# Joining the degree phase, three graph convolutions and a table stage of a message-passing kernel: the layers in one unrolled phase, the last two count blocks group by group, a third buffer of converted counts

## The chip, the cores and the metric

The kernel runs on one core of a Trainium2 chip. Its time is the device time of one execution in microseconds (us). Before the change the median of three runs is 2385.99 us (2383.3 to 2393.5). The profiled execution, from which every duration below is read, took 2393.84 us, with a span of 2392.2 us from its first to its last instruction.

## The reference

3125 nodes with 128 features each, 53125 directed edges (25000 random ones in both directions, and a loop on every node), sorted by destination, with 32 features on each edge. Two blocks follow each other. The first normalises x, applies three graph convolutions and adds the result to x; the second runs three steps of message passing and adds again. The change lies in the first block and in what prepares the second:

```
def gcn_layer(x, W, b, src, dst, num_nodes):
    h = x @ W
    deg = zeros(num_nodes).at[dst].add(1.0) + 1.0
    dinv = rsqrt(deg)
    coef = dinv[src] * dinv[dst]
    agg = zeros_like(h).at[dst].add(h[src] * coef[:, None])
    agg = agg + h * (dinv * dinv)[:, None]
    return agg + b

h = maximum(layernorm(x), 0)
x1 = relu(gcn_layer(h, W1, b1)); x2 = relu(gcn_layer(x1, W2, b2))
x = x + gcn_layer(x2, W3, b3)
h = maximum(layernorm(x), 0)
# three times:
m   = mlp(concat(h[src], h[dst], edge_attr))
agg = segment_sum(m, dst)
h   = layernorm(h + mlp(concat(h, agg)))
# out = x + h
```

## The kernel before, in words

The nodes are padded to 3200, that is 25 blocks of 128, in 7 groups (six of four blocks, one of a single block). A first phase ("load") loads and normalises. A second ("count") turns the edge list into a dense matrix of counts: for each source block (25 of them) 128 x 3200 bytes in `counts`, the diagonal included, and a row `deg` of degrees.

**Degree phase** (lines 971 to 1025). TensorE turns the degree row, repeated on all 128 partitions, into columns with 25 transposes (L978). ScalarE takes the root group by group (L998), VectorE the reciprocal (L1019) and 25 diagonal matrices `dinv_diag` (L1021), which TensorE multiplies by ones (L990), so that `dinv` has 1/sqrt(deg) along the columns on every partition. ScalarE copies each group to SBUF (L1007), VectorE scales the node features by it (L1015). TensorE also folds some weights of the later message step (L981 to L986).

**Convolution phase** `gcn_dense` (lines 1033 to 1129), run three times by a loop, with a barrier of all engines, a branch and a clearing of the semaphores between layers. `rows_out(n)` multiplies four node blocks by the layer's weights in float32 (L1043). ScalarE and VectorE split the product into three bfloat16 parts (L1092, L1108, L1094, L1111). `convert` (L967) turns one block of counts from bytes to bfloat16 into one of two buffers, the even blocks on ScalarE, the odd ones on VectorE. For each source block TensorE then multiplies each of the three parts by the block's counts, one matmul for each of the 7 groups of columns, into banks 0 to 6 (L1055): 25 x 3 x 7 = 525 matmuls in a layer. The last four (block, part) pairs are run group by group instead (L1065), so that a group's sum is finished early; `counted` says so to VectorE, which multiplies it by `dinv` (L1125), ScalarE adds the bias and clips (L1101), VectorE scales again (L1120). Then the next layer begins.

Beside it GpSimd (`split_on_pool`) and SyncE (`split_on_sync`) split the edge features into three bfloat16 parts and write them to `edge_table`, in 5 rounds in each layer (15 in all, of which two repeat a round). They use the first 20 blocks of `x_nm` as their buffer.

**Table stage** `gcn_out` (lines 1199 to 1244). SyncE reloads the overwritten part of x from HBM (L1205), ScalarE adds the last bias (L1212), TensorE turns the sums to rows (L1224), VectorE adds them to x (L1234) and measures mean and variance (L439, L443), and a pipeline over the 7 groups normalises (L450), turns (L494, L418), multiplies by two message weights (L503) and writes two tables for the message steps (L457, L459, L429, L461, L477, L513, L516). `rounds` writes out its order: in round r each stage works on group r minus its own offset, and the stages stand in a fixed order on each engine.

**Message steps** (from L1288) follow, three of them, whose gathers of rows from HBM GpSimd issues (L1455). The change does not touch them.

## Time and profile before

| | |
|---|---|
| median of three runs | 2385.99 us |
| the profiled execution | 2393.84 us |
| its span | 2392.2 us |
| TensorE busy | 1893.8 us (79%) |
| GpSimd busy | 1402.9 us (59%) |
| VectorE busy | 1138.9 us (48%) |
| ScalarE busy | 740.6 us (31%) |
| mean granted clock of TensorE | 0.823 |

Read it by stages and not by the whole: the shares are averages over phases with different limits. In the rows further down PE is TensorE's matmuls, PEld its weight loads, DVE VectorE, ACT ScalarE, POOL GpSimd, SPq the DMAs that SyncE issues. A float32 matmul shows as two instructions with two weight loads, a transpose as one. The granted clock of 1.00 is 2.4 GHz, 0.50 is 1.2 GHz.

### The profile page before, as it was taken

How to read it: one execution, taken by the hardware profiler on the slowest of the kernel's cores; microseconds unless marked ns; L12 is line 12 of the kernel's file. 1: busy time of each engine (PE TensorE's matmuls, PEld its weight loads, DVE VectorE, ACT ScalarE, POOL GpSimd, SP SyncE). 2: the span in 40 equal slices, each digit the busy share in tenths (PEclk: the TensorE clock that was granted, in tenths of full speed). 3: DMA queues.
4: the chain of work that ended last, by engine and by line, in shares of the span. 5: the costliest groups of instructions: out<-in, count | busy, mean ns of one | idle time of the engine just before them, and what ended most of it. 6: DMA issues, size and time to landing. Idle time of an engine off the chain costs nothing. (4 is left out here: it accounts for less than half of the span.)

```text
span 2392.2 us, 45564 instructions
## 1 busy us (share of the span) xinstructions
PE 1893.8 (79%) x11104; PEld 1435.4 (60%) x11140; DVE 1138.9 (48%) x3594; ACT 740.6 (31%) x1405; POOL 1402.9 (59%) x1437
## 2 busy tenths in 40 slices
PE   1566579898966888788885888888886879988987
PEld 1333355454544677677674777777764667767776
DVE  6999943333343344444442344444443344444443
ACT  5766634444442122222221122222221111111111
POOL 0333323232306777777773777777773777777774
PEclk9988989898987888987986788888786687787776
DMA  2000024242415545554542455555452455555542
GB/s 58 0 0 0 0 71 106 71 105 66 110 47 137 126 124 131 136 130 121 135 123 74 123 130 130 130 131 129 125 135 61 128 125 125 125 125 124 125 125 59
DMA packets 234042, 240.75 MB, mean 101 GB/s; under 512 B 77906, under 2 KB 199068, under 8 KB 233988
## 3 DMA queue, kind: packets, MB, share of 16 engines
q1 hardware_dynamic: 194052, 158.25, 24.9%
q0 software_dynamic: 39936, 81.87, 15.0%
q8 instruction: 23, 0.38, 0.1%
q14 instruction: 31, 0.25, 0.0%
HBM read 202.31 MB, written 37.66 MB: 100 GB/s over the span
## 5 line engine op out<-in xcount | busy, mean ns | idle before, releaser
L1455 POOL DMA_INDIRECT shared<-src_table,idx x1248 | 1186.2, 950 | 449.3 <-issue 340.5
L1504 ACT ACTIVATE shared<-bank,b_col 128x512 f32<-128x512 f32 x312 | 214.3, 687 | 888.5 <-PE bank L1595 885.6
L1595 PE MATMUL bank<-ident,shared 128*128 128x128 f32 x1248 | 287.7, 326 | 207.0 <-DMA shared<-src_table,idx 205.3
L1614 PEld LDWEIGHTS bank<-shared 128*128 128x128 f32 x2496 | 410.3, 248 | 27.7 <-issue 13.6
L1604 PE MATMUL bank<-w,shared 128*128 128x128 f32 x2496 | 426.1, 326 | 0.0
L1614 PE MATMUL bank<-shared 128*128 128x39 f32 x2496 | 404.3, 324 | 19.7 <-DVE shared L1330 13.7
L1595 PEld LDWEIGHTS bank<-ident,shared 128*128 128x128 f32 x1248 | 193.9, 164 | 357.1 <-DMA shared<-src_table,idx 279.3
L1604 PEld LDWEIGHTS bank<-w,shared 128*128 128x128 f32 x2496 | 388.3, 237 | 0.0
L1330 DVE TENSOR_TENSOR shared<-bank,b_neg 128x512 f32<-128x512 f32 x312 | 215.2, 690 | 244.1 <-PE bank L1604 242.4
L1055 PE MATMUL bank<-h_nm,wide 128*128 128x512 bf16 (+1 forms) x1458 | 294.8, 361 | 7.0 <-ACT h_nm L967 5.5
L1588 PE MATMUL bank<-shared,w1c_pair 96*128 96x512 bf16 x624 | 227.4, 452 | 37.0 <-DMA shared<-edge_table 37.0
L1293 DVE COPY idx<-src_sb 128x4 int32 (+1 forms) x312 | 60.1, 195 | 377.7 <-PE bank L1595 352.3
L1055 PEld LDWEIGHTS bank<-h_nm,wide 128*128 128x128 bf16 x1491 | 139.3, 99 | 159.0 <-issue 14.1
L917 POOL TENSOR_TENSOR shared<-shared,h_nm 128x275 int32 x104 | 84.2, 809 | 212.9 <-ACT h_nm L894 212.9
L825 DVE TENSOR_SCALAR wide<-key_iota,key,key_value 128x550 bf16<-128x550 int16 x416 | 192.2, 482 | 1.8 <-PEq L856 1.3
L967 DVE CAST h_nm<-shared 128x3200 bf16<-128x3200 uint8 x36 | 76.4, 2122 | 191.5 <-PE bank L1055 191.5
L967 ACT ACTIVATE h_nm<-shared 128x3200 bf16<-128x3200 uint8 x39 | 111.9, 2869 | 130.2 <-PE bank L1055 130.2
L931 POOL CAST x_nm<-x_nm 128x1024 bf16<-128x1024 f32 x15 | 15.7, 1044 | 222.1 <-DMA x_nm<-in_edge_q 222.1
L1592 PE MATMUL bank<-shared 117*128 117x512 bf16 x312 | 139.8, 448 | 0.0
L873 PE MATMUL bank<-wide,part_left 128*128 128x275 bf16 x832 | 133.7, 311 | 0.0
L1316 DVE TENSOR_SCALAR shared<-shared,win_node 117x512 bf16<-117x512 int16 x312 | 115.7, 371 | 28.4 <-DMA shared<-dst_short 28.3
L867 PE MATMUL bank<-part_left,ones_b 128*128 128x39 bf16 x416 | 29.0, 187 | 113.3 <-DVE part_left L829 112.9
(205 smaller groups left out, 1895.0 us busy)
## 6 DMA issues: line engine op xcount, KB each, us to landing
shared<-edge_table SPq DMA_DIRECT2D x312, 192.0 KB
shared<-dst_short SPq DMA_DIRECT2D x312, 117.0 KB
shared<-src_table,idx POOLq DMA_INDIRECT x1248, 2.5
edge_table<-x_nm SPq DMA_DIRECT2D x120, 128.0 KB, 2.4
shared<-dst_table SPq DMA_DIRECT2D x312, 29.2 KB
x_nm<-in_edge_q SPq DMA_DIRECT2D x15, 512.0 KB, 3.6
edge_table<-x_nm SPq DMA_DIRECT2D x120, 64.0 KB, 1.9
dst_table<-shared SPq DMA_DIRECT2D x47, 96.0 KB
```

The costliest lines, as they stand in the source:

```text
L825: dve.tensor_scalar(key_onehot[:, k % 2, t, 0:KEYS], key_iota[:, 0:KEYS], key[:, at], key_value[:, at], ALU.is_equal, ALU.mult)
L873: last = pe.matmul(sums[k % 2][:, h, :], src_onehot[:, k % 2, t, :], key_onehot[:, k % 2, t, h * HALF:(h + 1) * HALF], start=(t == 0), sto ...
L967: ins = eng.activation(to, frm, ACT.Copy) if act else eng.tensor_copy(to, frm)
L1055: last = pe.matmul(bank[m][:, 0:ng * P], parts[:, s, part, :], counts_bf[:, s % 2, cols(g, ng)], start=(s == 0 and part == 0), stop=False)
L1330: dve.tensor_tensor(group(r2[:, k, :]), group(y[k % 2][:, :]), b2_neg[:, :].unsqueeze(1).to_broadcast([P, TPC, P]), ALU.max).then_inc(relu ...
L1455: pool.indirect_dma_start(out=rows[:, j, :], out_offset=None, in_=src_old, in_offset=bass.IndirectOffsetOnAxis(ap=idx[:, j:j + 1].bitcast( ...
L1504: act.activation(r1[:, k % 2, :], z[k % 2][:, :], ACT.Relu, bias=b1_col[:, 0:1]).then_inc(relu1_done, 1)
L1588: pe.matmul(z[k % 2][:, :], w1c_pair[:, half, :], edge_in[:, k, half * CHUNK:(half + 1) * CHUNK], start=(half == 0), stop=False)
L1592: pe.matmul(z[k % 2][:, :], dst_win[:, k, :], onehot_t[:, k, :], start=False, stop=False)
L1595: ins = pe.matmul(z[k % 2][:, t * P:(t + 1) * P], rows[:, k * TPC + t, :], ident[:, :], start=False, stop=(t == TPC - 1), is_transpose=True)
L1604: ins = pe.matmul(y[k % 2][:, t * P:(t + 1) * P], r1[:, k % 2, t * P:(t + 1) * P], w2[:, :], start=True, stop=True)
L1614: ins = pe.matmul(acc[k % 2][:, 0:WIN], r2[:, k, t * P:(t + 1) * P], onehot[:, k, t, :], start=(t == 0), stop=(t == TPC - 1))
```

## The change

Five edits are made together.

- **Degree phase.** The 25 transposes become 25 matmuls whose stationary operand is one partition of `deg` (1 x 128) and whose moving operand is a single one, so that the degrees land in 25 columns of one bank. One root and one reciprocal serve all 25. One transpose turns the 128 x 25 result to 25 x 128 rows, ScalarE copies them, and 25 matmuls with a repeated column of the identity spread them. The diagonal matrices are gone. The conversions of count blocks 0 and 1 are moved into this phase, ahead of ScalarE's root and VectorE's reciprocal.
- **One phase.** The three layers are written out one after another in one phase, and the table stage follows in the same phase. Engines are ordered by semaphores alone (`evacuated` and `scaled` are new). `rows_out(l+1, 0)` stands in the middle of layer l's last blocks.
- **Last blocks.** The last two count blocks, all three parts of each, run group by group: six matmuls for each group instead of four. All earlier blocks are `streamed`. `rows_out(l, n+1)` now comes behind block 4n, where it stood ahead of it.
- **Third buffer.** A third converted block lies in the memory of four former tiles, now one tile `prep`.
- **Table stage.** The last bias is a row added to x by GpSimd ahead of the stage, in place of a pass of ScalarE. VectorE's last seven evacuations are the first entry of each of its rounds. x is reloaded as soon as the edge features are split, in 13 rounds. The pipeline's banks 4, 5 and 6 become 1, 2 and 3. One weight load (`b3g_row`) is added to the load phase.

```diff
-        WEIGHT_LOADS = 2 * LAYERS + 22
+        WEIGHT_LOADS = 2 * LAYERS + 23
...
+                          (b3g_row[:, :], row(b_gcn[LAYERS - 1], P)), (g_col[:, :], col(ln_g)), (be_col[:, :], col(ln_b))]
...
-                for n, (b, nb) in enumerate(GROUPS):
-                    for t in range(nb):
-                        last = pe.transpose(bank[n][:, t * P:(t + 1) * P], deg[:, cols(b + t, 1)], ident[:, :])
-                    last.then_inc(pe_done, 1)
+                for b in range(BLOCKS):
+                    last = pe.matmul(bank[0][:, b:b + 1], deg[0:1, cols(b, 1)], ones[0:1, 0:1], start=True, stop=True)
+                last.then_inc(columns_done, 1)
+                pe.transpose(bank[7][:, 0:P], w3[:, :], ident[:, :]).then_inc(turned, 1)
+                pe.wait_ge(inverted, 1)
+                pe.transpose(bank[6][0:BLOCKS, P:2 * P], dinv_nm[:, 0:BLOCKS], ident[:, :]).then_inc(pe_done, 1)
+                pe.wait_ge(spread, 1)
...
-                        last = pe.matmul(bank[n][:, t * P:(t + 1) * P], ones[:, :], dinv_diag[:, b + t, :],
+                        last = pe.matmul(bank[n][:, t * P:(t + 1) * P], ident[0:BLOCKS, b + t:b + t + 1].to_broadcast([BLOCKS, P]),
+                                         dinv_rows[:, :], start=True, stop=True)
...
+                def streamed(l, s):
+                    block_here(l, s)
+                    for part in range(3):
+                        ready(l, s, part)
+                        for m in range(NG):
+                            if l >= 1 and s == 0 and part == 0:
+                                pe.wait_ge(evacuated, (l - 1) * NG + m + 1)
+                            last = product(l, s, part, m)
+                    last.then_inc(block_used, 1)
+
+                def final(l):
+                    for s in range(STREAMED, BLOCKS):
+                        block_here(l, s)
+                    for m in range(NG):
+                        for s in range(STREAMED, BLOCKS):
+                            for part in range(3):
+                                if m == 0:
+                                    ready(l, s, part)
+                                last = product(l, s, part, m)
+                        last.then_inc(counted, 1)
+                        if m == 2 and l + 1 < LAYERS:
+                            rows_out(l + 1, 0)
+
+                rows_out(0, 0)
+                for l in range(LAYERS):
+                    for s in range(STREAMED):
+                        streamed(l, s)
+                        if s % GB == 0 and s // GB + 1 < NG:
+                            rows_out(l, s // GB + 1)
+                    final(l)
...
+                    if l + 1 < LAYERS:
+                        evacuate(l, 0)
+                        evacuate(l, 1)
+                        scale(l, 0)
+                        evacuate(l, 2)
+                        scale(l, 1)
+                        evacuate(l, 3)
+                        left_part(l + 1, 0)
+                        scale(l, 2)
+                        evacuate(l, 4)
+                        third_part(l + 1, 0)
+                        scale(l, 3)
+                        evacuate(l, 5)
+                        scale(l, 4)
+                        evacuate(l, 6)
+                        scale(l, 5)
+                        scale(l, 6)
...
+                def last_sums(n, b, nb):
+                    evacuate(LAYERS - 1, n)
...
+                nodes_on_dve(nodes, dve, (1, add_sums), first=[(0, last_sums)])
```

What this does to the order of instructions, at three places. TensorE in the degree phase, before (the waits in brackets are semaphores; `bank` is PSUM, a 128x1 output is a matmul of one column):

```order
L978 MATMUL bank<-ident,deg 128x128 x25
L981 MATMUL bank<-ident,w 128x128
L983 MATMUL bank<-u1b,part_left 128x128 [waits columns_ready]
L985 MATMUL bank<-b_col,u1b 128x1 [waits columns_ready]
L986 MATMUL bank<-b_col,w3u1b 128x1
L990 MATMUL bank<-h_nm,ones 128x128 [waits keys_ready]
L990 MATMUL bank<-h_nm,ones 128x128 x3
L990 MATMUL bank<-h_nm,ones 128x128 [waits keys_ready]
```

And after:

```order
L990 MATMUL bank<-ones,deg 128x1 x25
L992 MATMUL bank<-ident,w 128x128
L994 MATMUL bank<-ident,part_left 25x128 [waits inverted]
L998 MATMUL bank<-part_left,ident 128x128 [waits spread]
L998 MATMUL bank<-part_left,ident 128x128 x3
L1003 MATMUL bank<-u1b,part_left 128x128 [waits columns_ready]
L998 MATMUL bank<-part_left,ident 128x128 x12
L1006 MATMUL bank<-b_col,u1b 128x1 [waits columns_ready]
L1007 MATMUL bank<-b_col,w3u1b 128x1
L998 MATMUL bank<-part_left,ident 128x128 x9
```

The chain that ran group by group (transpose, root, reciprocal, diagonals) is now one chain for all groups, and TensorE waits twice in its middle, for `inverted` and for `spread`.

TensorE at the end of a layer, before (`h_nm` holds the two buffers of counts, `wide` the parts; L365 and L1131 are the end of the phase, its barrier and the branch back):

```order
L1055 MATMUL bank<-h_nm,wide 128x512 x6
L1055 MATMUL bank<-h_nm,wide 128x128
L1065 MATMUL bank<-h_nm,wide 128x512 [waits block_ready0,relu2_done]
L1065 MATMUL bank<-h_nm,wide 128x512 x23
L1065 MATMUL bank<-h_nm,wide 128x128 x4
L365 UNCONDITIONAL_BRANCH
L1131 UNCONDITIONAL_BRANCH [waits barrier_Pool_Activation_PE_DVE_SP_release]
```

And after, from the third group of layer 1's last blocks into layer 2 (`prep` is the third buffer):

```order
L1073 MATMUL bank<-prep,wide 128x512 x3
L1073 MATMUL bank<-h_nm,wide 128x512 x3
L1054 MATMUL bank<-wg,h_fm 128x128 [waits y_done,scaled]
L1054 MATMUL bank<-wg,h_fm 128x128 x3
...
L1073 MATMUL bank<-prep,wide 128x128 x3
L1073 MATMUL bank<-h_nm,wide 128x128 x3
L1073 MATMUL bank<-h_nm,wide 128x512 [waits evacuated,relu1_done,block_ready1]
L1073 MATMUL bank<-h_nm,wide 128x512 [waits evacuated] x5
L1073 MATMUL bank<-h_nm,wide 128x128 [waits evacuated]
L1073 MATMUL bank<-h_nm,wide 128x512 [waits relu1_done]
L1054 MATMUL bank<-wg,h_fm 128x128 [waits y_done,scaled]
```

No barrier stands between the layers any more. Instead the first seven matmuls of the new layer wait one by one for VectorE to have emptied their bank, behind the first weight product of that layer.

VectorE at the same place, after (L1189 empties a bank, L1195 scales, L1177 and L1183 are the first and the last part of the next layer's first group, L979 converts a block):

```order
L1189 TENSOR_TENSOR h_fm<-bank,dinv 128x512 [waits counted]
L1177 TENSOR_TENSOR part_left<-bank,wide 128x512 [waits relu1_done]
L1195 TENSOR_TENSOR h_fm<-h_fm,dinv 128x512 [waits relued]
L1189 TENSOR_TENSOR h_fm<-bank,dinv 128x512 [waits counted]
L1183 TENSOR_TENSOR wide<-part_left,wide 128x4x128 [waits relu1_done]
L1195 TENSOR_TENSOR h_fm<-h_fm,dinv 128x512 [waits relued]
L1189 TENSOR_TENSOR h_fm<-bank,dinv 128x512 [waits counted]
L1195 TENSOR_TENSOR h_fm<-h_fm,dinv 128x512 [waits relued]
L1189 TENSOR_TENSOR h_fm<-bank,dinv 128x128 [waits counted]
L1195 TENSOR_TENSOR h_fm<-h_fm,dinv 128x512 [waits relued]
L1195 TENSOR_TENSOR h_fm<-h_fm,dinv 128x128 [waits relued]
L979 CAST h_nm<-shared 128x3200 [waits counted]
```

The evacuations of groups 5 and 6, for which TensorE waits, stand behind two operations of the next layer's split and behind scalings.

## Rows read from the trace of the kernel before

**Rows 1.** Busy time in stretches of the span: convolutions, message steps; columns PE to POOL, PEclk, DMA.
```profile
321.90:683.70 361.80, 333.47 (x1689) 169.08 (x1725) 126.62 (x120) 148.02 (x104) 117.28 (x60) 0.94 0.35 87
734.80:2392.20 1657.40, 1368.22 (x7908) 1137.12 (x7908) 696.29 (x2355) 359.56 (x772) 1186.16 (x1248) 0.78 0.48 121
```
**Rows 2.** The page's costliest groups: busy, mean ns | idle before, releaser.
```profile
L1455 POOL DMA_INDIRECT shared<-src_table,idx x1248 | 1186.2, 950 | 449.3 <-issue 340.5
```
**Rows 3.** Timeline of the load phase: start, duration (us), engine, line.
```profile
20.82 0.43 SPq L565 DMA_DIRECT2D be_col<-in_ln_b  x1
24.08 0.22 DVE L663 CAST w1c_parts<-w1c 96x128 bf16<-96x128 f32 x1 [1.69 <-DMA be_col<-in_ln_b]
```
**Rows 4.** Timeline of the degree phase.
```profile
304.57 5.37 PE L978 MATMUL bank<-ident,deg 128*128 128x128 f32 x25 [3.11 <-PEq L369]
311.27 0.38 PE L985 MATMUL bank<-b_col,u1b 128*128 128x1 f32 x2 [0.37 <-ACT w3u1b L1002]
311.74 5.83 PE L990 MATMUL bank<-h_nm,ones 128*128 128x128 f32 x50
315.80 3.89 DVE L1015 TENSOR_TENSOR h_fm<-h_fm,dinv 128x512 f32<-128x512 f32 x7
```
**Rows 5.** Timeline: float32 matmuls in the message steps.
```profile
754.39 1.06 PE L1604 MATMUL bank<-w,shared 128*128 128x128 f32 x8
764.19 3.47 PE L1614 MATMUL bank<-shared 128*128 128x39 f32 x16
```
**Rows 6.** Timeline of the first layer's start.
```profile
321.92 2.07 PE L1043 MATMUL bank<-wg,h_fm 128*128 x8 [4.36 <-issue]
324.02 0.60 ACT L1092 ACTIVATE wide<-bank 128x512 bf16<-128x512 f32 x1 [2.39 <-PE bank L1043]
329.29 15.95 PE L1055 MATMUL bank<-h_nm,wide 128*128 128x512 bf16 x70 [1.82 <-ACT h_nm L967]
```
**Rows 7.** Busy time in stretches: each layer's first sums, then 92 us of layer 1.
```profile
329.29:333.57 4.28, 4.28 (x11) 1.63 (x11) 0.02 (x1) 0.00 (x0) 4.03 (x3) 0.51 0.54 124
450.84:456.48 5.64, 5.64 (x16) 2.12 (x15) 1.98 (x1) 0.00 (x0) 4.83 (x3) 0.51 0.57 133
572.70:575.79 3.09, 3.09 (x8) 1.13 (x8) 1.84 (x1) 0.00 (x0) 2.84 (x3) 0.50 0.60 137
334.00:426.00 92.00, 91.47 (x482) 45.87 (x490) 29.00 (x21) 37.30 (x22) 31.77 (x17) 1.00 0.42 102
```
**Rows 8.** Timeline from layer 1 to layer 2.
```profile
431.63 5.56 PE L1065 MATMUL bank<-h_nm,wide 128*128 128x512 bf16 x27 [0.35 <-ACT h_nm L967]
432.69 0.69 DVE L1125 TENSOR_TENSOR wide<-bank,dinv 128x512 f32<-128x512 f32 x1 [5.43 <-PE bank L1065]
450.84 11.42 PE L1055 MATMUL bank<-h_nm,wide 128*128 128x512 bf16 x44 [1.82 <-ACT h_nm L967]
```
**Rows 9.** Timeline from layer 2 to layer 3.
```profile
553.83 5.56 PE L1065 MATMUL bank<-h_nm,wide 128*128 128x512 bf16 x27 [0.35 <-ACT h_nm L967]
572.70 13.59 PE L1055 MATMUL bank<-h_nm,wide 128*128 128x512 bf16 x60 [1.82 <-ACT h_nm L967]
```
**Rows 10.** Timeline of ScalarE, VectorE and GpSimd in layer 1.
```profile
343.50 2.87 ACT L967 ACTIVATE h_nm<-shared 128x3200 bf16<-128x3200 uint8 x1 [0.96 <-PE bank L1055]
...
356.61 1.83 DVE L967 CAST h_nm<-shared 128x3200 bf16<-128x3200 uint8 x1 [6.64 <-PE bank L1055]
...
364.55 2.13 POOL L934 TENSOR_TENSOR x_nm<-x_nm 128x1024 f32<-128x1024 f32 x1
364.71 3.65 DVE L967 CAST h_nm<-shared 128x3200 bf16<-128x3200 uint8 x1 [4.29 <-PE bank L1055]
```
**Rows 11.** Timeline from layer 3 to the table stage's end.
```profile
674.51 5.56 PE L1065 MATMUL bank<-h_nm,wide 128*128 128x512 bf16 x27 [0.35 <-ACT h_nm L967]
692.65 0.69 DVE L1234 TENSOR_TENSOR x_nm<-x_nm,bank 128x512 f32<-128x512 f32 x1 [7.27 <-DMA x_nm<-in_x]
729.26 0.31 ACT L461 ACTIVATE shared<-shared 128x128 bf16<-128x128 f32 x1 [0.36 <-DVE shared L429]
```

More of the change, by code:

```diff
@@ L347, in gnn_program @@
         stats_begun = sem("stats_begun")
+        evacuated = sem("evacuated")
+        scaled = sem("scaled")
+        columns_done = sem("columns_done")
+        spread = sem("spread")
         feat_in = sem("feat_in")
@@ L401, in rounds, with nodes_on_dve @@
                         run(r - at, *GROUPS[r - at])
-        def nodes_on_dve(nodes, dve, *head):
+        def nodes_on_dve(nodes, dve, *head, first=()):
             def shift_of(n, b, nb):
@@ L502, in products @@
                     for t in range(nb):
-                        last = pe.matmul(bank[5 + half][:, t * P:(t + 1) * P], h_fm[:, cols(b + t, 1)],
+                        last = pe.matmul(bank[2 + half][:, t * P:(t + 1) * P], h_fm[:, cols(b + t, 1)],
                                          w1ab[:, half * P:(half + 1) * P], start=True, stop=True)
@@ L994, in _ @@
             @block.scalar
             def _(act):
[L996 to L998 removed]
+                convert(act, 0, True)
+                act.wait_ge(columns_done, 1)
+                act.activation(dinv_nm[:, :], bank[0][:, 0:BLOCKS], ACT.Sqrt, bias=1.0).then_inc(act_done, 1)
                 act.wait_ge(turned, 1)
@@ L1134, in gnn_program, with _ @@
+        with nc.If(sparse < 1):
+            with phase("gcn_dense") as block:
+                dense_layers(block)
+        with nc.Else():
+            with phase("features") as block:
+                @block.gpsimd
+                def _(pool):
+                    split_on_pool(pool)
+                @block.sync
+                def _(sp):
+                    split_on_sync(sp)
+            with nc.Fori(0, LAYERS) as layer:
                 with phase("gcn_table") as block:
```

390 lines of the change are left out of this document (215 added, 175 removed).

## The prediction, made before the changed kernel was run

> **What bounds the kernel now.** I read the busy time by stretches first, then the costliest groups, then the timeline wherever one phase gives way to the next. The message steps take 1657.4 us, 69% of the span, and there GpSimd's gathers set the pace: 1186.2 us busy and 449.3 idle before them, together 1635.5 [rows 1, 2]. The change leaves them alone, so I expect their time to stay. The convolutions take 361.8 us with TensorE busy for 333.5 [rows 1]; within a layer it is all but saturated (91.47 of 92 us at full clock, rows 7). So nothing is to be had inside a layer. The time lies where TensorE stands still: from 437.19 (431.63 + 5.56) to 450.84, from 559.39 to 572.70, and from 680.07 until VectorE's first addition at 692.65 [rows 8, 9, 11].
>
> **The change part by part.** The sum is made against the profiled execution, 2393.84 us, which lies 7.85 above the median of the runs; a difference is taken over to the median unchanged.
>
> *Load phase, +0.5.* One more weight load. An issue takes SyncE 0.43 us, and VectorE waits 1.69 us for the last load [rows 3], so it is paid in full, say 0.5; at least 0.
>
> *Degree phase, +3.9.* Before: from 304.57 to 319.69, 15.1 us [rows 4]. After, one chain. (a) 25 float32 matmuls of one column are 50 instructions, each with its own weight load of 128 columns. One-column instructions took 0.38/2 = 0.19 us alone and, of four in a row, about 0.12 each [rows 4]; 39 columns at low clock took 3.47/16 = 0.217 [rows 5]. That gives 6.0 to 10.9 us. TensorE comes from a barrier and then does little work for each instruction, so I take 9.5. (b) Root, reciprocal, transpose and copy, each 0.2 to 0.3 with its handover: 1.2. (c) 25 spreading matmuls, 50 instructions, 5.83 at full clock [rows 4] and 12.9 at half (2.07/8 = 0.26 each, rows 6); I take 7.0, since some of them will run at low clock. (d) 0.5 for the weight products that stand between them, 0.8 for the last copy and scaling. Sum 19.0, so +3.9; ends 14.3 (-0.8) and 26.3 (+11). The conversions moved here hide under (a): ScalarE's takes 2.87 and VectorE's 1.83 to 3.65 [rows 10].
>
> The row speaks for the cost of (a): the two one-column instructions, whose loads are of 128 partitions, cost nearly what wide ones do [rows 4]. The Trainium skill, page "TensorE: Matmul & The Clock Gate", section "Part 2: What happens when you issue a matmul", says that a weight load's time goes with its columns and not with its rows; by this rule a load of one partition saves nothing and (a) stays at 6 or more; if the time went with the rows, (a) could be a fraction of that and the phase some 5 us shorter. No row here has a one-partition load.
>
> *Start of layer 1, -4.6.* Before, 7.4 us pass from the first weight product (321.92) to the first sum (329.29), because a second product, the whole split and two conversions stand ahead of it. After, one product (2.07) and one copy (0.60 from 324.02) do [rows 6]: 2.8 us. The second part is ready in time: the first seven matmuls take 7 x 0.43 = 3.0 us at half clock, and the second part comes about 1.3 us behind the first. Ends: -3 (the second part late after all) and -7.7 (the clock stays high from the degree phase: 1.0 of the product and half of 4.28 us besides, rows 6, 7).
>
> *Three layers, -22.7.* Gone: the two gaps, 13.65 + 13.31 = 26.96 us [rows 8, 9]; the half-clock starts of layers 2 and 3, half of 5.64 and of 3.09 us = 4.4 [rows 7]; the 0.35 us wait for the last conversion, three times, 1.05 [rows 8, 9, 11]. Come in: five weight products that stood in the gaps now run in the stream, 1.06 us each at full clock [rows 5], 5.3. New: waits of the first seven matmuls of a layer for `evacuated`. I followed one group after another with 1.3 us of TensorE for each group (six matmuls in place of four, 5.56 us for 28, rows 8), 0.62 for a VectorE operation in a row (3.89 for 6.25 of them, rows 4) and 0.72 for ScalarE. The last group is counted 9.4 us after the last blocks begin; groups 5 and 6 are emptied at 10.8 and 11.6, where the new layer wants them at 10.4 and 10.6. With 0.15 for `scaled` ahead of the weight product TensorE stands 1.2 us. Behind that matmul nothing else is late: block 1 of the new layer is converted by about 15 (ScalarE, behind its last clip), and TensorE comes to it at 15.5, behind a weight product. GpSimd is now still splitting features at both boundaries, so I add 1.0 each: 2.2 x 2 = 4.4. Sum: -(26.96 + 4.4 + 1.05) + 5.3 + 4.4 = -22.7. Ends: -27 without any stall and -13 with 7 us at each. The third buffer is counted at nothing beyond the 1.05: a conversion (2.87 on ScalarE, rows 10) is shorter than the four microseconds that the other block keeps TensorE busy.
>
> The addition for GpSimd comes from one pair of rows: a VectorE conversion that takes 1.83 us took 3.65 where a GpSimd operation of 2.13 had begun 0.16 us ahead of it [rows 10]. The Trainium skill, page "SBUF — State Buffer", section "Who interferes with whom", says that a VectorE operation with two inputs in SBUF is locked out for the whole of a GpSimd instruction that reads SBUF. By that rule each scaling, with both inputs in SBUF, could wait up to 2.1 us and an evacuation, with one input in PSUM, not at all. GpSimd works 7 to 8 us in a round of about 18. The trace agrees for the conversion, and before the change no scaling met GpSimd.
>
> *Table stage, -9.1.* Before: from 680.07 to 729.57, 49.5 us, of which 12.6 pass before the first addition, mostly for the reload of x [rows 11]. After, x is there: 13 rounds of about 18 us from about 324 end near 560, far ahead of 650; GpSimd's bias row goes the same way. First addition: 0.75 us behind the last sum (four transposes, half of 1.06, and handovers). The rest, 36.9 us, is a loop of VectorE and ScalarE in series, and VectorE's rounds gain an evacuation at their head: four of 0.62 and a short one, 2.8. ScalarE's bias pass that goes was not in that loop. 0.75 + 36.9 + 2.8 = 40.4, so -9.1; ends -12 (evacuations hidden) and -6.
>
> Sum: 0.5 + 3.9 - 4.6 - 22.7 - 9.1 = -32.0. The profiled execution would come to 2361.8 and the median to 2354.0.
>
> **The rivals.**
> *A. Contention and cold clock eat half.* GpSimd's bursts fall on both boundaries, and the degree chain runs at 1.2 GHz throughout. For it: the conversion of 3.65 us, and that each start after a pause ran at 0.50 [rows 7]. Against: by my timeline the bursts fall beside the scalings, not upon them. Price: stalls of 7.0 in place of 2.2, twice, +9.6; degree phase +7: in all -15, 2371.
> *B. The clock holds from the degree phase on* and no boundary stalls beyond 1.2: degree 4.7 less, start 3.1 less, boundaries 2.0 less: -42, 2344. For it: only about 3 us of rest are left between the two phases. Against: the one-column matmuls.
> *C. Slower: a long unbroken run costs TensorE its full clock.* The sums are 720,000 columns, 300 us at 2.4 GHz, now with hardly a pause. If the granted clock fell to the run's mean of 0.82 within them, they would take 365 us, +65 against -32: 2419. It decides from 0.90 on (300/0.90 = 332). For it: the clock in the convolutions averages 0.94 and in the message steps 0.78 [rows 1]. Against: there the low stretches follow pauses, and 92 us in a row stood at 1.00 [rows 7].
> *D. The gain doesn't reach the end:* the message steps, starting 32 us earlier, take that much longer; 2386. For it nothing but their weight; against it the even pace of the gathers [rows 2].
>
> **How the numbers follow.** My forecast 0.66 (own range 2346 to 2364), A 0.14, B 0.10, C 0.05, D 0.05. The range from 2341 to 2373 takes in B and A and leaves out C and D. Half a per cent of the median is 12 us, about what a measurement of this kernel can tell from no change. Faster by more: forecast, B and most of A, 0.86; within it: D and the rest of A, 0.09; slower: C, 0.05.
>
> **What would show it.** Right: the first sum about 3 us behind the first weight product; no pause of TensorE over 3 us from there to the table stage and a granted clock of 1.00 throughout; the last sum near 656; the first addition within 1 us of it; the table stage about 40 us after the last sum; message steps of 1657 us. The degree phase's columns are right at 9 to 10 us. Wrong: a degree phase over 24 us, first matmuls of a layer that wait more than 4 us for `evacuated`, a granted clock under 0.95 within the sums, or gathers with a mean other than 950 ns.

## The result, and the profile after

The changed kernel takes 2374.78 us (median of 8 runs, 2371.39 to 2383.8) against 2388.52 for the kernel before beside it (8 runs): ratio 0.9948, 95% interval 0.993 to 0.9967. It is 13.7 us faster where 32.0 were forecast, just outside the range, and nearer to rival A (2371) than to the forecast. Two more sets on other chips gave medians of 2371.86 and 2367.25, which lie inside the range, with ratios of 0.9928 (0.9903 to 0.9953) and 0.9915 (0.9898 to 0.9932), 16.2 and 20.1 us under the kernel before beside them. So the gain is 14 to 20 us, 0.4 to 0.6 of the forecast.

The profiled execution took 2374.72 us (span 2373.1), 19.1 less than that of before. Its timeline, from the degree phase to the message steps; columns as in the rows ahead of the prediction:

```profile
307.25 10.81 PE L990 MATMUL bank<-ones,deg 1*128 1x1 f32 x50 [3.14 <-PEq L373]
...
319.45 2.07 PE L998 MATMUL bank<-part_left,ident 25*128 25x128 f32 x8 [0.35 <-ACT part_left L1017]
...
322.18 5.49 PE L998 MATMUL bank<-part_left,ident 25*128 25x128 f32 x24
...
328.54 4.21 PE L998 MATMUL bank<-part_left,ident 25*128 25x128 f32 x18
335.63 2.07 PE L1054 MATMUL bank<-wg,h_fm 128*128 128x128 f32 x8 [2.89 <-PEq L373]
...
448.76 1.41 PE L1073 MATMUL bank<-h_nm,wide 128*128 128x128 bf16 x8
449.26 2.44 POOL L938 TENSOR_TENSOR x_nm<-x_nm 128x1024 f32<-128x1024 f32 x1
449.65 2.60 DVE L1195 TENSOR_TENSOR h_fm<-h_fm,dinv 128x512 f32<-128x512 f32 x1
452.18 0.68 DVE L1189 TENSOR_TENSOR h_fm<-bank,dinv 128x512 f32<-128x512 f32 x1
452.91 0.39 PE L1073 MATMUL bank<-h_nm,wide 128*128 128x512 bf16 x1 [2.75 <-DVE h_fm L1189]
...
565.59 0.39 PE L1073 MATMUL bank<-prep,wide 128*128 128x512 bf16 x1 [1.41 <-DVE h_fm L1189]
...
673.65 0.69 DVE L1235 TENSOR_TENSOR x_nm<-x_nm,bank 128x512 f32<-128x512 f32 x1 [5.27 <-PE bank L1112]
...
722.00 0.38 DVE L1413 COPY idx<-src_sb 128x4 int32<-128x4 int32 x4 [9.41 <-PEq L1698]
```

And its busy time in stretches (columns of rows 1): the degree phase, the first sums, layer 1, the 4 us behind the first boundary, layer 2, the 4 us behind the second, layer 3, and the message steps.

```profile
307.25:333.88 26.63, 24.91 (x108) 23.33 (x108) 9.82 (x11) 7.43 (x13) 0.00 (x0) 0.50 0.00 1
338.38:344.50 6.12, 6.12 (x17) 2.35 (x18) 1.37 (x2) 3.39 (x2) 3.80 (x3) 0.51 0.32 105
345.00:452.00 107.00, 105.05 (x563) 52.57 (x560) 48.90 (x35) 42.91 (x30) 42.93 (x24) 1.00 0.47 117
453.00:457.00 4.00, 3.35 (x10) 1.26 (x11) 4.00 (x5) 3.68 (x3) 2.60 (x2) 0.57 0.54 126
457.00:566.00 109.00, 106.44 (x567) 53.07 (x565) 43.13 (x37) 45.41 (x33) 44.24 (x24) 1.00 0.48 119
566.00:570.00 4.00, 3.62 (x11) 1.49 (x12) 2.95 (x5) 3.44 (x3) 0.00 (x0) 0.57 0.44 108
570.00:673.00 103.00, 103.00 (x551) 51.48 (x550) 28.51 (x26) 38.29 (x23) 9.38 (x7) 1.00 0.05 13
712.90:2373.10 1660.20, 1350.53 (x7908) 1120.19 (x7908) 703.72 (x2355) 358.98 (x773) 1184.93 (x1250) 0.79 0.48 121
```

Against [rows 4] the degree phase took 26.6 us in place of 15.1, with TensorE at 1.2 GHz all the way. Against [rows 8, 9] the two gaps are gone, but TensorE stands up to 2.75 us at each boundary and then works at a granted clock of 0.57 for 4 us. In the table below every kernel's profiled execution is cut at the same points: first matmul of the degree phase ("until"), its last instruction, first sum ("start"), start of the last sum ("sums"), ScalarE's last instruction of the table stage ("table"), VectorE's first of the message steps ("exit"), end ("steps").

| kernel | until | degree | start | sums | table | exit | steps |
|---|---|---|---|---|---|---|---|
| before | 304.6 | 15.1 | 9.6 | 350.6 | 49.7 | 5.3 | 1657.4 |
| after | 307.3 | 26.6 | 4.5 | 334.6 | 39.9 | 9.1 | 1651.1 |
| r1_after_again | 307.7 | 26.6 | 4.5 | 334.5 | 40.0 | 9.2 | 1653.2 |
| r2_after_again | 307.3 | 26.0 | 4.5 | 333.4 | 40.0 | 9.3 | 1643.9 |
| e12 new degree alone | 305.5 | 26.6 | 9.2 | 349.7 | 49.5 | 5.3 | 1655.8 |
| e1 old degree | 306.7 | 15.4 | 4.5 | 328.3 | 40.8 | 9.2 | 1655.4 |
| e2 columns by transpose | 307.9 | 20.4 | 4.5 | 334.1 | 40.0 | 9.1 | 1651.3 |
| e14 same, 128 rows | 305.4 | 15.6 | 4.6 | 327.3 | 40.6 | 9.0 | 1658.1 |
| e13 128 rows alone | 309.6 | 22.4 | 4.2 | 335.9 | 40.5 | 9.1 | 1645.3 |
| e3 GpSimd pauses | 305.3 | 26.6 | 4.5 | 326.9 | 40.4 | 9.1 | 1655.2 |
| e4 evacuations first | 309.4 | 26.6 | 4.6 | 326.4 | 40.6 | 8.9 | 1645.3 |
| e9 two buffers | 307.3 | 26.0 | 4.5 | 355.4 | 40.7 | 9.0 | 1653.4 |
| e5 dense in Else | 308.6 | 26.6 | 7.8 | 327.3 | 40.0 | 5.3 | 1650.4 |
| e6 no table path | 306.6 | 26.6 | 3.9 | 333.7 | 40.0 | 5.3 | 1650.2 |
| e11 evacuations ahead | 306.7 | 26.6 | 4.6 | 335.3 | 38.6 | 9.1 | 1657.3 |
| c1_combined | 307.6 | 15.4 | 4.5 | 326.0 | 38.1 | 9.1 | 1652.4 |
| c1_again | 306.0 | 15.4 | 4.5 | 327.9 | 38.8 | 9.0 | 1641.8 |
| c2_all_edits | 306.1 | 13.8 | 3.6 | 323.4 | 38.4 | 9.1 | 1646.4 |

Read it by columns. The five in the middle repeat within 1.2 us for the same kernel; in the others the table stage stays within 0.9 where it is unaltered, and the sums are a case of their own (below). The first and the last column do not: the message steps spread from 1641.8 to 1658.1 though no kernel here touches them, and "until" from 304.6 to 309.6. So an edit is judged by its own column, and by the timed ratio only where it moves 10 us or so.

### The profile page after: what moved, and what is told of

Its sections match the earlier page's. It is cut to its first block and busy times, and to the rows that moved or that the text cites. A ratio compares the mean times of both kernels' runs of the same rounds, so it can differ in the third digit from the quotient of the medians.

```text
span 2373.1 us, 45419 instructions
## 1 busy us (share of the span) xinstructions
PE 1891.7 (80%) x11166; PEld 1429.1 (60%) x11166; DVE 1148.9 (48%) x3557; ACT 727.9 (31%) x1382; POOL 1388.1 (58%) x1436
## 5 line engine op out<-in xcount | busy, mean ns | idle before, releaser
L1734 PEld LDWEIGHTS bank<-shared 128*128 128x128 f32 x2496 | 396.9, 241 | 29.5 <-DVE shared L1430 15.6
L1734 PE MATMUL bank<-shared 128*128 128x39 f32 x2496 | 390.3, 317 | 21.0 <-DVE shared L1450 17.0
L1073 PE MATMUL bank<-h_nm,wide 128*128 128x512 bf16 (+1 forms) x1050 | 214.6, 362 | 4.1 <-DVE h_fm L1189 3.4
L829 DVE TENSOR_SCALAR wide<-key_iota,prep 128x550 bf16<-128x550 int16 x416 | 192.2, 482 | 3.0 <-PEq L860 1.3
L1073 PEld LDWEIGHTS bank<-h_nm,wide 128*128 128x128 bf16 x1050 | 98.0, 99 | 112.8 <-issue 5.6
L877 PE MATMUL bank<-wide,part_left 128*128 128x275 bf16 x832 | 139.8, 321 | 0.0
L1073 PE MATMUL bank<-prep,wide 128*128 128x512 bf16 (+1 forms) x525 | 109.5, 360 | 2.4 <-DVE h_fm L1189 2.4
L1444 DVE TENSOR_TENSOR wide<-wide,bank 128x39 f32 x208 | 40.8, 196 | 143.4 <-PE bank L1734 92.3
L935 POOL CAST x_nm<-x_nm 128x1024 bf16<-128x1024 f32 x13 | 13.5, 1036 | 157.6 <-DMA x_nm<-in_edge_q 157.6
```

What stands on the lines that cost most here:

```text
L829: dve.tensor_scalar(key_onehot[:, k % 2, t, 0:KEYS], key_iota[:, 0:KEYS], key[:, at], key_value[:, at], ALU.is_equal, ALU.mult)
L877: last = pe.matmul(sums[k % 2][:, h, :], src_onehot[:, k % 2, t, :], key_onehot[:, k % 2, t, h * HALF:(h + 1) * HALF], start=(t == 0), sto ...
L1073: return pe.matmul(bank[m][:, 0:ng * P], parts[:, s, part, :], count_bufs[(l * BLOCKS + s) % 3][:, cols(g, ng)], start=(s == 0 and part == ...
L1734: ins = pe.matmul(acc[k % 2][:, 0:WIN], r2[:, k, t * P:(t + 1) * P], onehot[:, k, t, :], start=(t == 0), stop=(t == TPC - 1))
```

## The experiments

**The changed kernel again, twice.**

> The changed kernel once more, unaltered, as the measure for the runs beside it. Theory: the places where the forecast failed come back the same, since they follow from the program: a degree phase of 26.6 us at a granted clock of 0.50, sums of 334.8 us with a clock near 0.6 just behind both boundaries, 9.1 us from the end of the table stage to VectorE's first operation of the message steps; ratio to before 0.995. Rival: they are chance of one execution (a cold clock that another execution doesn't have); then the degree phase lies near 19 us, the clock behind the boundaries at 1.00, and the ratio nearer 0.990.

> The changed kernel again, as the measure beside the two combinations on one chip. Theory: its stages come back as in the two executions seen so far (degree phase 26.6, sums 334.5 to 334.8, table stage 39.9 to 40.0), the median 2370 to 2375, ratio 0.993 to 0.995. Rival: another execution has other stages (sums off by more than 2 us), and what was read from single traces needs a bound.

Degree phase, start, table stage and exit came back within 0.6 us, the sums within 1.2. They follow from the program.

**The degree phase: before's chain in the new kernel, and the new chain in the kernel before.**

```diff
# e1_old_degree: in after
-                    last = pe.matmul(bank[0][:, b:b + 1], deg[0:1, cols(b, 1)], ones[0:1, 0:1], start=True, stop=True)
+                        last = pe.transpose(bank[n][:, t * P:(t + 1) * P], deg[:, cols(b + t, 1)], ident[:, :])
...
-                                         dinv_rows[:, :], start=True, stop=True)
+                        last = pe.matmul(bank[n][:, t * P:(t + 1) * P], ones[:, :], dinv_diag[:, b + t, :],
+                                         start=True, stop=True)
# e12_new_degree_alone: the opposite edit, in before
```

> The changed kernel with the degree phase as it was (25 transposes, roots and diagonal matrices group by group), the first two conversions still in it. Theory: the new chain is what costs, because its one-column matmuls take 0.22 us each and its spreading matmuls all run at half clock; the old chain lets the stages overlap, so the phase takes 15 to 17 us in place of 26.6, about 10 us less in all (ratio to before 0.991 instead of 0.995). The start of layer 1 stays 4.5 us. Rival: the phase is long because the conversions that were moved into it hold ScalarE and VectorE up; then it stays at 22 us or more, and no more than 4 us come back.

> The kernel before with the new degree chain alone (one-column matmuls, one root and reciprocal, one transpose, spreading; no conversions in it). Theory: the loss belongs to the chain and not to its company: the phase takes 26 us here too, 11 more than the 15.1 of before, the rest as before; ratio 1.004 to 1.005. Rival: with the conversions gone ScalarE and VectorE answer sooner and the phase takes 22 us or less.

e1: 15.4 us, median 2359.02, ratio 0.9871 (0.984 to 0.9901). e12: 26.6 us, median 2403.18, ratio 1.0052 (1.0032 to 1.0072). The new chain costs 11.2 to 11.5 us in either kernel, with conversions beside it or without, so they are not the cause. That e1's sums also fell, by 6 us, was not expected; it is taken up with the boundaries.

**Which half of the chain.** e2 takes 25 transposes for the columns, with a root for each group and ScalarE's conversion behind the roots, and keeps the rest. e14 is e2 with the spreading over all 128 partitions. e13 is the changed kernel with that second edit alone.

```diff
# e14, e13: 128 rows; GpSimd clears the unused ones
-                        last = pe.matmul(bank[n][:, t * P:(t + 1) * P], ident[0:BLOCKS, b + t:b + t + 1].to_broadcast([BLOCKS, P]),
+                        last = pe.matmul(bank[n][:, t * P:(t + 1) * P], ident[:, b + t:b + t + 1].to_broadcast([P, P]),
```

> The changed kernel with the degrees brought into columns by the 25 transposes of before (seven roots, one for each group, then one reciprocal); the single transpose back and the 25 spreading matmuls stay. It splits the cost of the new chain. Theory A (the one-column matmuls are dear, the spreading is dear too because nothing warms the clock): the 25 transposes take 5 to 6 us in place of 10.8, the spreading stays at half clock, 13.3 us from first to last; the phase takes 21 to 23 us. Rival B (the spreading ran at half clock only because the one-column matmuls ahead of it are too little work): the spreading falls to 7 or 8 us as well and the phase to 16 or 17.

> The kernel of the run with columns by transposes, and its 25 spreading matmuls over all 128 partitions (the 103 unused rows hold zeros that GpSimd writes at the start of the phase) instead of 25. In the run with 25 rows they began at a granted clock of 1.00 and fell to 0.50 while TensorE was never idle. Theory A (the narrow matmuls themselves let the clock fall): over 128 rows the 50 instructions stay at 1.00 and take 6 to 6.5 us plus the weight products, against 12.4 from first to last; the phase takes 13.5 to 15 us, below the 15.1 of before. Rival B (the clock falls from the rest ahead of them, 2.4 us, whatever they are): it falls again to 0.50 and the phase stays at 20 us.

> The changed kernel with its one-column matmuls kept and only the spreading over 128 partitions instead of 25 (zeros in the unused rows). Theory A (the narrow matmuls keep the clock down; wide ones bring it up from a cold start after a few us): the first eight instructions still take 2.07 us, later ones 0.12 each, the spreading 8 to 10 us in place of 13.3, the phase 21 to 23. Rival B (after the one-column matmuls the clock stays low for the rest of the phase, whatever follows): 26 us as before.

TensorE's timeline in the degree phase, e2:

```profile
307.93 4.35 PE L991 MATMUL bank<-ident,deg 128*128 128x128 f32 x25 [3.14 <-PEq L373]
...
315.60 1.15 PE L999 MATMUL bank<-part_left,ident 25*128 25x128 f32 x8 [2.42 <-ACT part_left L1019]
...
317.10 4.98 PE L999 MATMUL bank<-part_left,ident 25*128 25x128 f32 x24
...
322.95 4.20 PE L999 MATMUL bank<-part_left,ident 25*128 25x128 f32 x18
```

e14:

```profile
313.08 1.16 PE L1000 MATMUL bank<-part_left,ident 128*128 128x128 f32 x8 [2.42 <-ACT part_left L1024]
...
314.30 2.84 PE L1000 MATMUL bank<-part_left,ident 128*128 128x128 f32 x24
...
317.34 2.25 PE L1000 MATMUL bank<-part_left,ident 128*128 128x128 f32 x18
```

e13:

```profile
309.61 10.25 PE L990 MATMUL bank<-ones,deg 1*128 1x1 f32 x50 [3.14 <-PEq L373]
...
321.34 2.07 PE L999 MATMUL bank<-part_left,ident 128*128 128x128 f32 x8 [0.37 <-ACT part_left L1022]
...
323.63 4.60 PE L999 MATMUL bank<-part_left,ident 128*128 128x128 f32 x24
...
328.44 2.25 PE L999 MATMUL bank<-part_left,ident 128*128 128x128 f32 x18
```

The transposes take 4.4 us where the one-column matmuls take 10.8, which gives back 6.2 of the 11.5. The spreading is the clearer lesson. In e2 and e14 TensorE has the same wait of 2.42 us ahead of it, the first eight instructions cost the same (1.15 and 1.16), and TensorE never rests afterwards. With 128 rows the granted clock stayed at 1.00 and the last 18 took 0.125 us each; with 25 rows it fell to 0.50 and they took 0.233. The granted clock by stretches, e2 (elapsed, TensorE busy, clock) and then e14:

```profile
315.60:317.10 1.50, 1.50 (x10) 1.00 0.00 0
317.10:327.20 10.10, 10.05 (x47) 0.53 0.00 0
```

```profile
313.10:319.60 6.50, 6.50 (x56) 1.00 0.00 0
```

In e13 the 128 rows brought the clock up from 0.50 within the spreading:

```profile
323.60:326.00 2.40, 2.40 (x14) 0.50 0.00 0
326.00:328.40 2.40, 2.40 (x18) 0.73 0.00 0
328.40:330.70 2.30, 2.29 (x20) 1.00 0.00 0
```

Its phase took 22.4 us, as expected. So both halves cost, 6.2 us for the columns and 4.8 for the narrow spreading (20.4 less 15.6; with the one-column matmuls ahead of it, 4.2: 26.6 less 22.4). e14's phase was 15.6 and not 13.5 to 15: the 2.42 us are TensorE waiting for a copy that stands behind ScalarE's conversion (309.83 to 312.69). The medians, 2369.62, 2362.17 and 2363.60, have ratios of 0.9928, 0.9883 and 0.9888.

**The boundaries: GpSimd kept away, or VectorE's order altered.**

```diff
# e3_pool_pauses: rounds 0 to 4, wait, 5 to 9, wait, 10 to 12
-                split_on_pool(pool)
+                split_on_pool(pool, ((5, NG), (10, 2 * NG)))   # after these rounds: pool.wait_ge(scaled, ...)
# e4_evac_first: VectorE
                         evacuate(l, 3)
                         left_part(l + 1, 0)
-                        scale(l, 2)
                         evacuate(l, 4)
                         third_part(l + 1, 0)
-                        scale(l, 3)
                         evacuate(l, 5)
-                        scale(l, 4)
                         evacuate(l, 6)
+                        scale(l, 1)   # then, for layer 3, convert its second block; then 2 to 6
```

> The changed kernel with GpSimd's splitting in three pieces (5, 5 and 3 rounds), each waiting until VectorE has scaled all groups of the layer, so that GpSimd reads nothing at the two boundaries. Theory A: GpSimd's bursts stretch VectorE's scalings from 0.6 to 2.0 to 2.6 us there and so make TensorE stand 5.8 us and lose its clock; without them the scalings take 0.6, TensorE waits under 1.5 us at each boundary, the clock stays at 1.00, and the sums take 327 to 330 us in place of 334.8: 5 to 8 us less. Rival B: VectorE's queue order alone makes TensorE wait (scalings ahead of evacuations); then the waits shrink by less than half and the sums stay above 332 us. Last reload of x still done before 650, nothing lost.

> The changed kernel with VectorE's order at a boundary altered: all seven evacuations, the first scaling and the split of the first product come first, scalings 2 to 7 behind them; GpSimd untouched. Theory A (a scaling locked behind GpSimd delays the evacuation queued behind it, and that is what TensorE waits for): TensorE's waits for evacuations fall from 5.8 us to under 1, the clock stays at 1.00 and the sums take 327 to 329 us, 6 to 8 less. Rival B (the clock falls behind a boundary for another reason than the waits): the waits go, the clock still drops to about 0.6 there, and only 2 to 5 us come back.

VectorE at the first boundary in e3, the same operations as in the rows of after, and the only wait left behind them:

```profile
447.17 0.68 DVE L1204 TENSOR_TENSOR h_fm<-h_fm,dinv 128x512 f32<-128x512 f32 x1
447.77 0.68 DVE L1198 TENSOR_TENSOR h_fm<-bank,dinv 128x512 f32<-128x512 f32 x1
...
448.51 0.39 PE L1082 MATMUL bank<-h_nm,wide 128*128 128x512 bf16 x1 [0.38 <-DVE h_fm L1198]
```

TensorE's stretches in e4:

```profile
345.00:451.00 106.00, 105.88 (x564) 0.99 0.48 119
451.00:562.00 111.00, 109.74 (x590) 1.00 0.46 115
562.00:667.00 105.00, 104.58 (x558) 1.00 0.11 27
```

Each gives back what the boundaries had taken: sums of 326.9 and 326.4 in place of 334.6, medians 2366.05 and 2363.15 beside 2371.86. In e3 the scaling that had taken 2.60 us beside GpSimd's subtraction takes 0.68. In e4 VectorE's scalings are still slow beside GpSimd (six in 7.21 us), but nothing that TensorE wants soon is queued behind them. In both the clock stayed at 0.99 or 1.00 across the boundaries. So the drop to 0.57 followed TensorE's stand and was no effect of its own.

This also explains e1, e14 and e5, whose sums fell to 328.3, 327.3 and 327.3 with nothing altered at the boundaries. GpSimd's subtraction began 0.5 us behind the new layer's first matmul in after (449.26 against 448.76), and 2.1 us behind it in e1:

```profile
436.37 1.41 PE L1078 MATMUL bank<-h_nm,wide 128*128 128x128 bf16 x8
...
438.47 2.46 POOL L939 TENSOR_TENSOR x_nm<-x_nm 128x1024 f32<-128x1024 f32 x1
439.06 3.46 DVE L1200 TENSOR_TENSOR h_fm<-h_fm,dinv 128x512 f32<-128x512 f32 x2
```

There it stretches a scaling too, but one with no large evacuation behind it, and the waits are 0.38 and 0.65. In e14 and e5 the subtraction began 3.45 and 3.37 us behind that matmul, and the waits are 0.38 and 0.41. e14:

```profile
434.52 1.41 PE L1080 MATMUL bank<-h_nm,wide 128*128 128x128 bf16 x8
...
436.31 0.39 PE L1080 MATMUL bank<-h_nm,wide 128*128 128x512 bf16 x1 [0.38 <-DVE h_fm L1196]
...
437.97 2.45 POOL L938 TENSOR_TENSOR x_nm<-x_nm 128x1024 f32<-128x1024 f32 x1
```

In e13 it began 1.51 us behind, and TensorE waited 1.22 and 1.75. So a shift of 1.6 us between two engines at the first boundary goes with waits of 3.4 or of 1.0 us; the sums differ by over 6 us over both boundaries.

**The third buffer.**

```diff
# e9_two_buffers
-            to, frm = count_bufs[g % 3], counts[:, g % BLOCKS, 0:NODES]
+            to, frm = count_bufs[g % 2], counts[:, g % BLOCKS, 0:NODES]
# a layer's first two blocks are converted behind the last scaling
```

> The changed kernel with two buffers of converted counts instead of three; the first two blocks of the next layer are converted once the last group is emptied and scaled. Theory: the third buffer is what lets the layers join. Without it the first sum of a layer waits for the rest of VectorE's queue and a conversion, 5 to 9 us at each boundary, with the clock at 0.50 behind it (2 to 3 us each), and 0.35 us before the last blocks: sums of 348 to 358 us in place of 334.6, ratio to before 1.000 to 1.004. Rival: TensorE waits for evacuations there anyway, so the conversions hide behind them; then the sums grow by less than 6 us.

TensorE's waits round the first boundary:

```profile
441.37 5.58 PE L1073 MATMUL bank<-h_nm,wide 128*128 128x512 bf16 x18 [3.05 <-ACT h_nm L979]
...
459.98 6.68 PE L1073 MATMUL bank<-h_nm,wide 128*128 128x512 bf16 x21 [7.57 <-DVE h_nm L979]
```

355.4 us, in the range expected, ratio 1.004 (1.0024 to 1.0055). The buffer is worth 20.8 us of sums. In this arrangement without it the joined layers are no faster than before's 350.6: the new layer waits 7.57 and 5.45 us for its first block, and the last two, which must both be there before group by group begins, bring 3.05 and 2.49 more. Two buffers with the last blocks as they were before, four matmuls to a group, were not run; so the share of the buffer alone is not separated from that of the longer end.

**The way out of the branch.**

```diff
# e5_dense_in_else
-        with nc.If(sparse < 1):          # dense phase
+        with nc.If(sparse >= 1):         # table path
...
-        with nc.Else():                  # table path
+        with nc.Else():                  # dense phase
# e6_no_table_path: no If, no Else, the dense phase alone
```

> The changed kernel with the two branches swapped: the table path stands first under the condition that is not met, the dense phase stands in the Else. Theory A: the 9.1 us between the table stage and VectorE's first operation of the message steps hold a jump over the whole code of the other path, whose target has to be fetched; with the dense phase last there is no such jump, so the gap falls to about 5.3 as before the change, and the jump now stands ahead of the first weight product, where 1.75 us may grow to 5. Net 0 to -4 us. Rival B: the gap comes from the barrier behind a long phase (SyncE's last stores): it stays at 9 us wherever the code lies.

> The changed kernel without the path for graphs of high degree: no condition, no jump, the dense phase alone. That path is left out of the program (this graph doesn't take it). Theory A (the jump costs): 9.1 us before the message steps become 5 or so, and the 1.75 before the first weight product become shorter: 4 to 5 us less. Rival B (it is the barrier and the stores): within 1 us of the changed kernel at both places.

VectorE's first operation of the message steps, with its idle time, in e5 and in e6 (9.41 in after):

```profile
715.63 0.38 DVE L1413 COPY idx<-src_sb 128x4 int32<-128x4 int32 x4 [5.66 <-PEq L1698]
```

```profile
716.06 0.38 DVE L1292 COPY idx<-src_sb 128x4 int32<-128x4 int32 x4 [5.64 <-PEq L1577]
```

The exit falls from 9.1 to 5.3 in both. In e5 the way from the degree phase to the first weight product grows from 1.75 to 4.99 instead, in e6 it is 1.21. The 3.8 us go with the jump over the other path's code and move with it; without it they are gone. The Trainium skill, page "Runtime: NRT & Kernel Launch", section "Instruction fetch mechanics", says that a taken branch to a target outside the fetched window has to fetch it first. The place agrees; that the time is a fetch no row shows. Neither timed ratio (0.9933 and 0.9921) can tell so little from the changed kernel's.

**The last evacuations.**

```diff
# e11_evac_ahead
-                nodes_on_dve(nodes, dve, (1, add_sums), first=[(0, last_sums)])
+                for n in range(NG):
+                    evacuate(LAYERS - 1, n)
+                nodes_on_dve(nodes, dve, (1, add_sums))
```

> The changed kernel with VectorE emptying all seven groups of the last layer ahead of the table stage's rounds, not one in each round. Theory: the forecast's 2.8 us for evacuations in the rounds lie on the path; out of them they run beside TensorE's last groups (one in 1.3 us, 0.69 us each). The first addition comes 0.3 us later than 0.65 behind the last sum, and the stage takes 37.2 to 37.8 us in place of 39.9: 2 to 2.7 less. Rival: VectorE waits in these rounds for ScalarE or TensorE anyway, so an evacuation there is hidden; then the stage stays at 39.5 to 40.2.

38.6 us, 1.3 to 1.4 less than after and half of what was expected; in the combinations 38.1 to 38.8. So about half of the evacuations' cost had been hidden already; behind which waits stays open.

**Combinations.** c1 and c1_again are e1, e4 and e11 together. c2 is e14, e4, e3 and e11 together, with ScalarE's first conversion moved to the head of its queue.

> The changed kernel with three edits that helped alone: the degree phase of before, all seven evacuations ahead of scalings 2 to 7 at a boundary, and the last layer's evacuations ahead of the table stage's rounds. Theory: they add up, since they lie in different stages: degree phase 15.4 us, sums 326.4, table stage 38.6, together 21 us less than the changed kernel: 2350, ratio to before 0.983 to 0.986. Rival: the sums are set by where GpSimd's bursts fall, which the shorter degree phase moves by 11 us; then they are anywhere from 326 to 334 and up to 7 us are missing.

> The combination (degree phase of before, evacuations ahead of scalings, last evacuations ahead of the table stage) again. Its stages were 21 us shorter than those of the changed kernel (11.2 + 8.5 + 1.8); its median was 12 lower. Theory: the 21 are real and the difference is spread of the message steps from run to run (1645 to 1658 us in the traces so far): here its median lies 17 to 23 under r2_after_again's. Rival: part of the gain is given back in the message steps; then they read 4 us or more longer than in r2_after_again's trace and the medians differ by 14 or less.

> The changed kernel with the degree phase made of the 25 transposes and the spreading over 128 partitions, ScalarE's conversion at the head of its queue (so that its 2.9 us lie beside the transposes), evacuations ahead of scalings, GpSimd kept off both boundaries, and the last evacuations ahead of the table stage. Theory: degree phase 12.5 to 13.5 us (15.55 less the 2.4 us that TensorE waited behind that conversion), sums 323 to 326, table stage 38 to 39: 3 to 5 us less than c1_again, ratio 0.981 to 0.985. Rival: with the conversion first the roots come late and the transposes' end waits for them, so the phase stays at 15 us; and GpSimd's pauses bring nothing where the evacuations come first already (sums 326).

c1's stages were as expected, its median of 2360.24 (ratio 0.9875, 0.9847 to 0.9903) was 10 us over 2350. On another chip, beside the changed kernel, it took 2346.93 against 2367.25, 20.3 less, ratio 0.9842 (0.9821 to 0.9862), its message steps 2.1 us shorter than that kernel's. So nothing is given back there in the traces, and the difference between the two sets is put down to their spread. c2 is the fastest: 2344.87 us, ratio 0.9823 (0.9807 to 0.984), 42.5 us under the kernel before beside it, 22.4 under the changed one. Its degree phase of 13.8 us is 1.3 under before's. TensorE's clock in its spreading and over its layers:

```profile
312.00:318.60 6.60, 6.52 (x56) 1.00 0.00 0
324.00:640.00 316.00, 315.47 (x1680) 0.99 0.37 91
```

Against c1_again it gains 2.1 us, where 3 to 5 were expected; the two intervals overlap.

## Why the prediction was wrong

Forecast and measured, profile against profile. The exit and the message steps had no term of their own. From the degree phase to the exit, the stages that the change touches, the forecast adds up to -32.5 and the traces to -15.6; the medians differ by 13.7, 16.2 and 20.1.

| step | forecast | measured |
|---|---|---|
| until the degree phase | +0.5 | +2.7 |
| degree phase | +3.9 | +11.5 |
| start of layer 1 | -4.6 | -5.1 |
| three layers | -22.7 | -16.0 |
| table stage | -9.1 | -9.8 |
| exit | 0 | +3.8 |
| message steps | 0 | -6.2 |
| sum | -32.0 | -19.1 |

**Degree phase: the step that failed first.** The mechanism was right, one chain, instruction by instruction; the sizes of two terms were off. The range reached from 14.3 to 26.3, the measured 26.6 lies 0.3 beyond its dear end, and I took 19.0, with (c) near its cheap end. For (a) I took 9.5 us and it took 10.8. For (c) I took 7.0, "since some of them will run at low clock"; they all did, and the 50 spread from 319.45 to 332.75, 13.3 us, of which 1.7 are the weight products between them (0.5 in the forecast's (d)). So 1.3 + 4.6 + 1.2 = 7.1 of the 7.6 us are accounted for. I had read 5.83 us for before's matmuls with 128 rows [rows 4] as the full-clock price of these. It is that (e14: the same count in 6.5 with the products); but the rows of before could not tell that with 25 rows the clock would not hold, and e2 and e14 show it. The half-clock price of rows 6 (12.9 us), which I had called an end, came nearer than 7.0: the 50 instructions took 11.6 without the products.

The rule cited on weight loads agrees with the trace: eight spreading instructions cost 1.15 us with 25 rows and 1.16 with 128, at one clock. A load does not get cheaper with fewer rows, as the Trainium skill says ("TensorE: Matmul & The Clock Gate", "Part 2: What happens when you issue a matmul").

**Three layers: 6.7 us short.** The layer's inside, the gaps that went and the products that came in were right. "With 0.15 for `scaled` ... TensorE stands 1.2 us" holds where GpSimd is away: e3's waits are 0.8 for evacuations at each boundary. The failed term is the addition of 1.0 for GpSimd. No row gave that 1.0. It had been priced as a delay, and it is a place in a queue: a scaling stretched to 2.60 held back the evacuation behind it, and TensorE waited 3.4 us for evacuations at the first boundary and 2.4 at the second, with about 0.6 ahead of each weight product (forecast 0.15). That is some 1.4 us over the forecast's 4.4 by evacuations alone and nearly 1 more by the products. The second miss is the clock, taken as 1.00 throughout: the 15 matmuls behind each boundary took 4.42 and 4.52 us, at a clock of 0.57 over 4 us, where e1's took 2.93, together 3.1, and the first sums stayed at half clock for 6.1 us in place of 4.28, another 0.9. Together 1.4 + 0.9 + 3.1 + 0.9 = 6.3 of the 6.7. The rule cited from the Trainium skill ("SBUF — State Buffer", "Who interferes with whom") agrees with the trace on the stretch: two inputs in SBUF, stretched to 2.60 beside a GpSimd operation of 2.44, while the evacuation from PSUM took 0.68. I had the rule's 2.1 us for a scaling in hand and took 1.0 because "by my timeline the bursts fall beside the scalings"; e1 shows that a shift of 1.6 us decides this, and such a timeline is not that exact.

**Exit: a step that was not there.** 3.8 us, by e5 and e6 the price of the jump over the table path, which the change had lengthened and moved behind the layers. I costed what each engine does in the phases and not what lies between them.

**Right.** The start of layer 1 (first sum 2.75 us behind the first product, forecast 2.8). The table stage, 39.9 against 40.4, its first addition 0.65 us behind the last sum; in it the evacuations were overrated, 2.8 against the 1.3 of e11. Gathers of 949 ns, and GpSimd done well ahead of the table stage. The third buffer was "counted at nothing beyond the 1.05": true of the steps inside a layer, but by e9 most of what joining the layers gained hangs on it, 20.8 us in that arrangement.

**Until the degree phase, and the message steps.** +2.7 and -6.2 lie inside what other kernels here show with the same code (305.3 to 309.6 until the phase; 1641.8 to 1658.1). No cause is claimed. The weight load may be worth its 0.5.

**The rivals.** A named the right causes, a cold degree phase and GpSimd's bursts; it priced the stand at 7.0 us a boundary, measured 3 to 4. B is out by the degree phase's clock. C is out: 103 us stood at 1.00 in layer 3 with TensorE never idle. (Its 300/0.90 is 333, not 332.) D is out: the message steps were no longer.

## What to carry to other kernels

Before a wait is priced, ask what is queued behind it and who waits for that; putting the operations that the bounding engine wants soon ahead of those that a neighbour can stretch took 8 us off without making anything faster (e4). When a chain of tiny matmuls replaces full ones, price it at the low clock, and compare with the same work over all 128 partitions. And a jump over long code between two phases is a term of its own, here 3.8 us.

## What the runs showed of the hardware

- With the same waits ahead and no rest between, 50 float32 instructions over 25 partitions began at a granted clock of 1.00 and fell to 0.50 (11.6 us from first to last with the products between); over 128 partitions they stayed at 1.00 (6.5 us). In e13 the clock rose from 0.50 to 1.00 within the same work over 128 partitions.
- A jump over the code of the path not taken cost 3.8 us at the exit or 3.2 at the entry, on a path where no engine works. The two "instruction" queues carried 34 and 33 packets in after, 33 and 33 in e5, 32 and 29 in e6; the fall in e6 goes with code that is not there, so they don't tell what fills the time, and that stays open.
- One-column float32 matmuls cost 0.205 to 0.216 us an instruction at a granted clock of 0.50 to 0.53, 39 columns at 0.50 cost 0.217 [rows 5]. The 25 transposes of 128 columns took less than half of what the 25 one-column matmuls did (4.35 us against 10.81).
